# Flamingo block: the residual stream kept with features on partitions, and three queue orders redone

**Profile.** One profiled execution on the slowest core, in us unless ns is written; L12 is line 12 of the kernel. 1 busy time (PEld: TensorE's weight loads), 2 busy tenths in 40 slices (PEclk: granted clock), 3 DMA queues, 4 the chain that ended last, 5 costly groups with the idle time before them and its releaser, 6 DMA issues.

```text
span 1561.1 us, 56985 instructions
## 1 busy us (share of the span) xinstructions
PE 1503.8 (96%) x24322; PEld 1027.7 (66%) x24322; DVE 1319.9 (85%) x2181; ACT 1147.4 (74%) x1938; POOL 1150.5 (74%) x1158
## 2 busy tenths in 40 slices
PE   5779999999999999999999999999999999999986
PEld 4346666666666676676667666666666666666664
DVE  7688888888888888888888888888888888888862
ACT  3467777777777777777777777777777777777762
POOL 4867877878787777778777877878787777878750
PEclk9899999999999999999999999999999999999998
DMA  7011111211131121113111211211131121112111
GB/s 213 1 28 42 39 29 27 53 28 41 46 74 41 28 51 43 41 41 79 28 28 43 64 42 40 67 28 28 47 73 41 41 52 28 28 27 53 28 33 47
DMA packets 50867, 70.67 MB, mean 45 GB/s; under 512 B 9396, under 2 KB 24504, under 8 KB 50616
## 3 DMA queue, kind: packets, MB, share of 16 engines
q1 hardware_dynamic: 48072, 64.41, 17.6%
q10 hardware_dynamic: 2544, 2.62, 0.5%
HBM read 18.77 MB, written 1.05 MB: 13 GB/s over the span
## 4 chain that ended last, share of the span: by engine, by line
PE 92%; DVE 2%; issue 2%; POOL 2%; ACT 2%; DMA 1%; SPq 0%; POOLq 0%; ACTq 0%; DVEq 0%
PE KB L442 33%; PE TQ L456 11%; PE M L522 10%; PE TQ L508 10%; PE SP L478 10%; PE M L557 9%; PE M L571 4%; PE M L533 1%; PE M L542 1%; PE M L421 1%; DMA gates<-in_g_ffn 1%; POOL PB L1046 1%; PE M L534 1%; POOL T L1060 0%; PE SP L344 0%
## 5 line engine op out<-in xcount | busy, mean ns | idle before, releaser
L442 PE MATMUL KB<-Wqkv,YT 128*128 128x512 f32 x1152 | 610.2, 619 | 15.0 <-ACT YT L653 10.7
L1060 POOL TENSOR_TENSOR T<-T 128x512 f32<-128x512 f32 x384 | 480.7, 1274 | 0.8 <-DVE T L887 0.7
L1071 POOL TENSOR_TENSOR T<-T,RN 128x512 f32<-128x512 f32 x384 | 388.6, 1044 | 93.3 <-ACT RN L663 93.3
L884 DVE TENSOR_TENSOR T<-KB,TA 128x512 f32<-128x512 f32 x384 | 261.9, 682 | 101.7 <-ACT SQ L745 97.3
L745 ACT ACTIVATE SQ<-KB 128x512 f32<-128x512 f32 x384 | 229.2, 597 | 103.3 <-PE KB L442 101.2
L898 DVE TENSOR_REDUCE SSQ<-SQ 128x8 f32<-128x512 f32 x384 | 254.9, 675 | 46.5 <-ACT SQ L745 46.5
L887 DVE TENSOR_TENSOR T<-KB,TB 128x512 f32<-128x512 f32 x384 | 260.7, 679 | 0.0
L456 PEld LDWEIGHTS TQ<-ident,T 128*128 128x128 f32 x1536 | 181.7, 142 | 110.7 <-issue 81.5
L442 PEld LDWEIGHTS KB<-Wqkv,YT 128*128 128x128 f32 x1152 | 181.7, 191 | 74.4 <-issue 25.2
L456 PE MATMUL TQ<-ident,T 128*128 128x128 f32 x1536 | 219.9, 276 | 3.9 <-ACT OTS L714 2.4
L478 PEld LDWEIGHTS SP<-KT,QT 64*32 64x32 f32 x12288 | 128.8, 105 | 129.2 <-issue 89.1
(11 more groups left out here) (75 smaller groups left out, 1750.8 us busy)
## 6 DMA issues: line engine op xcount, KB each, us to landing
PW<-PT SPq DMA_DIRECT2D x336, 128.0 KB
Wqkv<-in_L_ffn_Wqkv SPq DMA_DIRECT2D x15, 512.0 KB, 4.7
Wo<-in_L_ffn_Wo SPq DMA_DIRECT2D x6, 512.0 KB, 4.8
PW<-PT SPq DMA_DIRECT2D x48, 64.0 KB
W<-in_L_ffn_W SPq DMA_DIRECT2D x6, 341.0 KB
Wqkv<-in_L_ffn_Wqkv ACTq DMA_DIRECT2D x3, 512.0 KB, 9.3
T<-in_ctx ACTq DMA_DIRECT2D x4, 256.0 KB, 6.3
X<-in_x SPq DMA_DIRECT2D x4, 256.0 KB, 5.8
```

Source lines behind the costliest of these rows:

```text
L442: mm(KB[i % 2][:, :], YT[:, t * P:(t + 1) * P], Wqkv[:, layer(n) % 2, c * CH:(c + 1) * CH], start=True, stop=True).then_inc(chunk_mm, 1)
L884: tt(T1[:, (8 * n + i) % T1S, :].rearrange("p (k d) -> p k d", k=HPC), raw.rearrange("p (k d) -> p k d", k=HPC), wide(TA[:, layer(n):layer ...
L1060: tt(v, v, T2[:, (8 * n + i) % T2S, :], ALU.add).then_inc(added, 1)
L1071: tt(v, v, wide(r.rearrange("p (h a) -> p h a", a=1), 2, DH), ALU.mult).then_inc(qk_ready, 1)
```

**Starting point.**

| what | value |
|---|---|
| time, median of 3 runs | 1561.26 us (1559.97 to 1563.44) |
| profiled execution | 1562.88 us, span 1561.1 us |
| granted TensorE clock | 0.99 of full speed |
| TensorE matmul busy | 1503.8 us (96%) |
| VectorE busy | 1319.9 us (85%) |
| GpSimd busy | 1150.5 us (74%) |
| ScalarE busy | 1147.4 us (74%) |
| chain that ended last, by engine | PE 92%, DVE 2%, issue 2%, POOL 2%, ACT 2%, DMA 1% |

**Task.**

```python
x = x + tanh(g_xattn[0]) * xattn(layernorm(x), ctx)      # once
x = x + tanh(g_ffn[0]) * layers(layernorm(x))            # six layers, below
def shift_tokens(t):                 # upper 64 features come from the token before
    a, s = split(t, 2, -1)
    s = pad(s, ((0, 0), (1, 0), (0, 0)))[:, :-1]
    return concatenate([a, s], -1)
for i in range(6):                   # t: 8 sequences x 256 tokens x 128 features
    t = attn_layer(shift_tokens(t), Wqkv[i], q_scale[i], k_scale[i], Wo[i]) + t
    t = ffn_layer(shift_tokens(t), ln_g[i], ln_b[i], W1[i], b1[i], W2[i], b2[i]) + t
# attn_layer: 16 heads of 64, l2norm and rotary on q and k, windows of 32 that see
#             themselves and the window before, output times Wo
# ffn_layer:  layernorm, W1 (128 -> 682), a * gelu(gate), W2 (341 -> 128)
```

**Modification.** The stream becomes `YF`, features on partitions. The prologue turns it once; the projection and the last product hold the weight matrices as weights and stream 256 tokens, so that their results come out with features on partitions; both shifts of tokens are ScalarE copies one column on. Two transposes (`turn_xs`) turn the shifted stream for the layernorm, whose statistics and normalization read PSUM. At the end the stream is turned back before the last sum, and the output leaves in four parts instead of two. The orders of TensorE, ScalarE, VectorE and GpSimd are rewritten.

```diff
-CHUNKS = [..., (1, 4), (1, 1), (1, 5), (1, 2), (1, 3)]
+CHUNKS = [..., (1, 4), (1, 5), (1, 1), (1, 2), (1, 3)]
-PARTS = [(0, 12), (12, 16)]
+PARTS = [(0, 4), (4, 8), (8, 12), (12, 16)]
-        Y = sb("Y", [P, NB * TILES, D])
+        YF = sb("YF", [P, NB, SEQ])
+        Y = V[:, 2, :, :]...
 # TensorE, prologue
             for b in range(NB + 3):
...
+                turn_y(b - 5)
 # TensorE, the order of a step
             def step(n):
-                project(n - 3, 0); turn_y(n); project(n - 3, 1); qkv(n, 0); turn(n - 1, 0)
-                qkv(n, 1); turn(n - 1, 1); turn(n - 1, 2); qkv(n, 2); turn(n - 1, 3)
-                sims(n - 1, 0, 0); sims(n - 1, 0, 1); turn(n - 1, 4); sims(n - 1, 0, 2)
-                qkv(n, 3); turn(n - 1, 5); qkv(n, 4); sims(n - 1, 0, 3)
-                attend(n - 2, 0, 0); shifted(n - 3); attend(n - 2, 0, 1); ffn_out_mm(n - 4)
-                turn(n - 1, 6); turn(n - 1, 7); qkv(n, 5); sims(n - 1, 1, 0); sims(n - 1, 1, 1)
-                qkv(n, 6); sims(n - 1, 1, 2); sims(n - 1, 1, 3); qkv(n, 7); turn_xn(n - 3)
-                qkv(n, 8); attend(n - 2, 1, 0); ffn_in_mm(n - 3, 0); qkv(n, 9)
-                attend(n - 2, 1, 1, 0); ffn_in_mm(n - 3, 1); attend(n - 2, 1, 1, 1)
-                qkv(n, 10); qkv(n, 11); ffn_in_mm(n - 3, 2)
+                qkv(n - 1, 7); sims(n - 2, 1, 1); sims(n - 2, 1, 2); sims(n - 2, 1, 3)
+                qkv(n - 1, 8); turn_xn(n - 4); qkv(n - 1, 9); ffn_in_mm(n - 4, 0)
+                attend(n - 3, 1, 0); qkv(n - 1, 10); qkv(n - 1, 11); ffn_in_mm(n - 4, 1)
+                attend(n - 3, 1, 1); ffn_in_mm(n - 4, 2); project(n - 3, 0); qkv(n, 0)
+                project(n - 3, 1); turn(n - 1, 0); qkv(n, 1); turn(n - 1, 1); turn(n - 1, 2)
+                qkv(n, 2); turn(n - 1, 3); sims(n - 1, 0, 0); turn(n - 1, 4); qkv(n, 3)
+                sims(n - 1, 0, 1); sims(n - 1, 0, 2); sims(n - 1, 0, 3); qkv(n, 4)
+                turn(n - 1, 5); turn_xs(n - 3); turn(n - 1, 6); ffn_out_mm(n - 4)
+                attend(n - 2, 0, 0); sims(n - 1, 1, 0); attend(n - 2, 0, 1)
+                qkv(n, 5); qkv(n, 6); turn(n - 1, 7)
             def project(m, r):
-                for blk in range(BLK):
-                    last = mm(M0t[:, t, :], OTS[:, blk, t * P:(t + 1) * P], Wo[:, layer(m) % 2, blk, :],
+                for blk in range(4 * r, 4 * r + 4):
+                    last = mm(M0[:, 0:SEQ], Wo[:, layer(m) % 2, blk, :], OTS[:, blk, :],
-            def shifted(q):
...
-                mm(fx, shift[:, :], YC[:, q % 2, :, D // 2:D], start=True, stop=False, skip_group_check=True)
-                mm(fx[:, 1, :], carry[:, :], YC[:, q % 2, 0, D // 2:D], start=False, stop=True,
+            def turn_xs(q):
...
+                for t in range(TILES):
+                    last = tr(M1[:, t * P:(t + 1) * P], XS[:, t * P:(t + 1) * P], ident[:, :])
             def ffn_out_mm(q):
-                for t in range(TILES):
-                    for k in range(len(FC)):
-                        last = mm(M0t[:, t, :], U[0:rows, k, t * P:(t + 1) * P], W2[0:rows, layer(q) % 2, k, :],
+                for k in range(len(FC)):
+                    last = mm(M0[:, 0:SEQ], W2[0:rows, layer(q) % 2, k, :], U[0:rows, k, :],
+            def turn_out(i):
...
+                    last = tr(KB[i % 2][:, k * P:(k + 1) * P], YF[:, b, t * P:(t + 1) * P], ident[:, :])
 # ScalarE (its order is rewritten as well)
             def evac_y(n):
-                f(YT[0:D // 2, :], M1[0:D // 2, 0:SEQ], ACT.Copy)
-                f(YT[D // 2:D, 1:SEQ], M1[D // 2:D, 0:SEQ - 1], ACT.Copy)
+                f(YT[0:D // 2, :], YF[0:D // 2, n % NB, :], ACT.Copy)
+                f(YT[D // 2:D, 1:SEQ], YF[D // 2:D, n % NB, 0:SEQ - 1], ACT.Copy)
-            def low_half(q):
-            def high_half(q):
+            def skew(q):
+                f(XS[0:D // 2, :], YC[0:D // 2, q % 2, :], ACT.Copy)
+                f(XS[D // 2:D, 1:SEQ], YC[D // 2:D, q % 2, 0:SEQ - 1], ACT.Copy)
             def normalize_xs(q):
-                    last = f(XN[:, t, :], XS[:, t, :], ACT.Identity, ...)
+                    last = f(XN[:, t, :], M1[:, t * P:(t + 1) * P], ACT.Identity, ...)
 # VectorE (its order is rewritten as well)
             def stats(q):
-                    last = dve.bn_stats(BS[:, t, :], XS[:, t, :])
+                    last = dve.bn_stats(BS[:, t, :], M1[:, t * P:(t + 1) * P])
             def finish(i):
-                stt(out=Y[:, t0:t1, :], in0=Y[:, t0:t1, :], ...)
+                stt(out=X1[:, t0:t1, :], in0=KB[i % 2]..., ...)
 # GpSimd: scale(n, 1) to scale(n, 5), add(n, 6) and add(n, 7) move past the step's end
```

More of the change, by code:

```diff
@@ L32 @@
 QK_SCALE = 8.0
-CHUNKS = [(0, 0), (0, 1), (0, 2), (0, 3), (1, 0), (0, 4), (0, 5), (1, 4), (1, 1), (1, 5), (1, 2), (1, 3)]
+CHUNKS = [(0, 0), (0, 1), (0, 2), (0, 3), (1, 0), (0, 4), (0, 5), (1, 4), (1, 5), (1, 1), (1, 2), (1, 3)]
 ROPES = [c for c in CHUNKS if c[1] < 4]
+VALUES = [c for c in CHUNKS if c[1] > 3]
 T1S = 12
@@ L39 @@
 SQS = 4
-PARTS = [(0, 12), (12, 16)]
+PARTS = [(0, 4), (4, 8), (8, 12), (12, 16)]
 def flamingo_kernel(nc, x, ctx, g_xattn, g_ffn, wqkv, q_scale, k_scale, wo, ln_g, ln_b, w1, b1, w2, b2,
-                    c_cos, c_sin, c_mask, c_ident, c_shift, c_carry, out):
+                    c_cos, c_sin, c_mask, c_ident, out):
     x_v = x.rearrange("b (t p) d -> p (b t) d", p=P)
@@ L75, in flamingo_kernel @@
         identb = sb("identb", [P, P], BF16)
-        shift = sb("shift", [P, P])
-        carry = sb("carry", [P, P])
         negh = sb("negh", [P, NB * TILES])
@@ L101, in flamingo_kernel @@
         OTS = sb("OTS", [P, BLK, SEQ])
-        YC = sb("YC", [P, 2, TILES, D])
-        XS = sb("XS", [P, TILES, D])
+        YC = sb("YC", [P, 2, SEQ])
+        XS = sb("XS", [P, SEQ])
         XN = sb("XN", [P, TILES, D])
@@ L238, in either, with bank_read @@
                     return
+        def bank_read(eng, n, i):
+            if i < 0:
+                n, i = n - 1, i + len(CHUNKS)
+            if not live(n):
+                return
+            if CHUNKS[i] in ROPES:
+                eng.wait_ge(rope_done, 8 * n + ROPES.index(CHUNKS[i]) + 1)
+            else:
+                eng.wait_ge(v_evac, 4 * n + VALUES.index(CHUNKS[i]) + 1)
         block = es.enter_context(nc.Block())
@@ L358, in mixed, with turn_y @@
                 last.then_inc(f_o, 1)
+            def turn_y(b):
+                if not 0 <= b < NB:
+                    return
+                pe.wait_ge(y_ready, b + 1)
+                after(pe, yf_in, b - 1)
+                for t in range(TILES):
+                    last = tr((M0, M1)[b % 2][:, t * P:(t + 1) * P], Y[:, b * TILES + t, :], ident[:, :])
+                last.then_inc(xt_mm, 1)
             pe.wait_ge(ident_in, 16)
@@ L371, in step @@
             def step(n):
+                qkv(n - 1, 7)
+                sims(n - 2, 1, 1)
+                sims(n - 2, 1, 2)
+                sims(n - 2, 1, 3)
+                qkv(n - 1, 8)
+                turn_xn(n - 4)
+                qkv(n - 1, 9)
+                ffn_in_mm(n - 4, 0)
+                attend(n - 3, 1, 0)
+                qkv(n - 1, 10)
+                qkv(n - 1, 11)
+                ffn_in_mm(n - 4, 1)
+                attend(n - 3, 1, 1)
+                ffn_in_mm(n - 4, 2)
                 project(n - 3, 0)
-                turn_y(n)
+                qkv(n, 0)
                 project(n - 3, 1)
-                qkv(n, 0)
                 turn(n - 1, 0)
@@ L382, in step @@
                 sims(n - 1, 0, 0)
+                turn(n - 1, 4)
+                qkv(n, 3)
                 sims(n - 1, 0, 1)
-                turn(n - 1, 4)
                 sims(n - 1, 0, 2)
-                qkv(n, 3)
+                sims(n - 1, 0, 3)
+                qkv(n, 4)
                 turn(n - 1, 5)
-                qkv(n, 4)
-                sims(n - 1, 0, 3)
+                turn_xs(n - 3)
+                turn(n - 1, 6)
+                ffn_out_mm(n - 4)
                 attend(n - 2, 0, 0)
-                shifted(n - 3)
+                sims(n - 1, 1, 0)
                 attend(n - 2, 0, 1)
-                ffn_out_mm(n - 4)
-                turn(n - 1, 6)
+                qkv(n, 5)
+                qkv(n, 6)
                 turn(n - 1, 7)
[L396 to L419, removed]
-                for t in range(TILES):
-                    last = tr(M1[:, t * P:(t + 1) * P], Y[:, (n % NB) * TILES + t, :], ident[:, :])
-                last.then_inc(xt_mm, 1)
+                if n == 0:
+                    turn_y(6)
+                    turn_y(7)
             def qkv(n, i):
@@ L448, in turn @@
                 pe.wait_ge(qk_ready, 8 * m + g + 1)
[L449 to L454, removed]
+                if g == 0:
+                    tq_free(ot_evac, 2 * (m - 2) + 2)
+                    tq_free(tq_evac, 8 * m + -1)
+                elif g == 1:
+                    tq_free(ot_evac, 2 * (m - 2) + 2)
+                    tq_free(tq_evac, 8 * m + 0)
+                elif g == 2:
```

(189 more changed lines are left out.)

67 lines of the change are left out of this document (24 added, 43 removed).

**After the run.** Faster: a run takes 3.5% less time than it did.

| what | before | after |
|---|---|---|
| time, median of 4 runs | 1561.49 us | 1507.37 us (1506.33 to 1508.99) |
| ratio, 95% interval | | 0.9654 (0.9637 to 0.9670) |
| span of the profiled execution | 1561.1 us | 1504.7 us |
| granted TensorE clock | 0.99 | 0.993 |
| a step without pauses, mark to mark | 30.53 us | 29.12 us |

The change saves 54 us, 3.5%. The mark of a step is the start of the shift matmul before, and of the transposes of the shifted stream (`turn_xs`) after; the fourth step is the first that has one. Between the spans 56.4 us are missing: 5.1 up to the fourth mark, 50.9 in the 45 steps behind it (131.81 to 1504.05 against 126.69 to 1448.02), 0.4 behind those.

The account below looks back on a forecast made before the run. TensorE, busy 96%, bounds the kernel; 0.59 + 0.2 + 0.45, about 1.2 us a step or 59 us, less 4 us for prologue and end gives 1506 us; with 7 us of waits, 1513 us, range 1492 to 1543.

Parts of the forecast that it names:

- The shift matmuls: TensorE's queue: shift and carry matmuls leave, 0.59 us a step including the switch away from attention and back.
- The wider stream with held weights: Projection and last product on TensorE: 256-column passes take projection halves from 3.57 to 3.5 us, together 0.2 us saved.
- Six runs of small attention matmuls a step instead of nine: TensorE's order: a run costs about 0.23 us; two fewer, beside one counted with the shift, give 0.45 us a step.
- Waits: VectorE, busy 85%, would have under 3 us of slack; 0.15 us a step allowed for new waits, 7 us.
- Prologue and end: Prologue gains eight turns and copies of the stream, the end a turn before each store: some 4 us more.
- The strongest way to the other side: New order holds TensorE for VectorE or ScalarE by 1.5 us a step, ending at 1577 us; chance of slower 0.10.

**Why the prediction was right, and which sizes were off.**

The kernel went from 1561.5 to 1507.4 us; forecast were 1513 us. **The main cause is that TensorE's queue, which sets the step without any idle time, became 1.41 us shorter in a step of 30.53 us.** By TensorE's rows 0.71 us of it are the q, k and v chunks, the scores and the attention, which are the same matmuls in an order with six runs of small attention matmuls a step instead of nine; 0.59 are the shift and carry matmuls, 0.17 the wider stream, and 0.06 went back in the other rows. That mechanism was forecast, at 1.24 us before waits. The sizes of its parts were partly off: 0.17 us a step too little in the queue and 0.14 too little in pauses cancelled, so that the mean step, 1.12 us shorter where 1.09 were forecast, came out this close by luck.

- **The shift matmuls, forecast 0.59 us a step.** Their rows were 0.59 us, and all of it left the queue. Alone they are worth less: put back by themselves into the changed kernel, two matmuls of their shapes cost 0.45 us a step and 18 us in all, at a place between full-height matmuls; left out alone of the old kernel they gave 0.42 us and 16 us, not the 28 that 0.59 us make in 48 steps. There about 0.17 us of the 0.59 had covered the wait of the second attention run for the first. In the new order a score run stands between the two and covers that wait instead: the attention's rows did not grow (3.26 us against 3.42).
- **The wider stream with held weights, forecast 0.2 us a step. This step of the prediction failed.** With 128 columns at a time put back alone the kernel took 1504.1 us, no more than the changed one, and the unpaused step differs by 0.05 us (29.17 against 29.12). The rows of the projection and the last product differ by 0.16 us, near the forecast, but the queue without idle time that the forecast assumed is not quite that behind them: the turns of q and k (transposes on TensorE) then wait for GpSimd, and took 1.02 us in the changed kernel against 0.91 with the narrow passes. TensorE's time went nearly by the columns streamed (3.57 us against 3.45 for the projection), and 45 us more of weight loads did not lengthen the kernel. The forecast also read 1.60 us for the old last product, which is the length of a row that overlaps the next; from start to start it was 1.44 and fell to 1.39, not from 1.60 to 1.4.
- **Six runs of small attention matmuls a step instead of nine, forecast 0.45 us for two runs saved, beside one that was counted with the shift matmuls.** This term was too small: the rows of chunks, scores and attention lost 0.71 us. Breaking two of the runs again cost 42 us (30.03 us a step), breaking three 71 us (30.80 us, slower than the old kernel). TensorE's own share was 0.57 and 0.79 us a step, 0.22 for a broken score run and 0.35 for a broken attention run where 0.23 was forecast for either; the rest were new waits, for GpSimd's scaling of q and k and for ScalarE's mask copy. So the runs saved are the largest part of the gain. Waits avoided are little of it: in the old kernel's steady stretch TensorE never stood idle for over 0.1 us, and the one delay that its rows show, a chunk that took 0.96 us where others in such a place took 0.86, is 0.10 of the 0.71.
- **Waits, allowed 0.15 us a step and put down to VectorE.** It was 0.29 us (mean step 29.41 against 29.12), and not VectorE, whose slack by the forecast's own figures was about 3.3 us, not under 3. TensorE stopped inside runs of small matmuls or just behind them with no engine named, and each of the 14 pauses of 0.15 us and longer ended 1.2 to 1.5 us after a load of instructions had landed; they add up to 8.2 of the 12.7 us that the longer steps cost. The Trainium skill, "Runtime: NRT & Kernel Launch", section "Instruction fetch mechanics", says that an engine's sequencer fetches its program in 16 KiB blocks over its own DMA queue, and that the cost of crossing a block is "mostly hidden". The trace agrees on the blocks (184 loads, 3.01 MB), and on "mostly" as far as 151 of the 165 loads of the steady stretch have no such pause behind them, but the others were dear. In ten of the 14 cases transfers, mostly of attention weights, kept the DMA engines busy for over half of the microsecond before the load landed, against 24 of the 151. With the narrower passes, 3.98 loads a step instead of 3.81, the pauses moved into other steps. That the load is what holds TensorE, and that busy DMA engines make it late, is argued from these coincidences; no run moved a load or a transfer.
- **Prologue and end, forecast 4 us longer.** TensorE reached the feed-forward part of the fourth step 5.1 us earlier. In the old kernel the second and third step waited 4.2 and 4.9 us for the attention's input, which was a turn by TensorE and a copy out of its bank; from the stored, already turned stream the copy was there in time, and TensorE waited 2.7 and 3.3 us for VectorE. From 30 us on to that point the granted clock was 0.92 before and 0.95 after; its part in the 5.1 us was not told apart. The end behind the steps differed by 0.4 us.

The strongest way to the other side, a new order that holds TensorE for another engine by 1.5 us a step, did not come with this order. It was real, though: moving three pieces of work by one or two places each made the kernel 71 us slower, and the chain that ended last then ran over ScalarE, VectorE and GpSimd for 46% of the span.

**What to carry to other kernels.**

When one engine's queue has no idle time, price a change by what it takes out of that queue, and read the price from start to start of the neighbours, but ask what the removed piece was covering. Change the order and the work together only with the loops through the other engines in view: moving pieces by one or two places cost up to 71 us here, with not one matmul added. Streaming 256 columns instead of 128 for each held weight gained 0.05 us a step here: the rows shrank by 0.16, and a wait for another engine behind them took most of it back.

**What the runs showed of the hardware.**

A run of small matmuls (64 rows) cost TensorE 0.22 to 0.35 us beside its matmuls when full-height matmuls stood on both sides. Part of the price lies in the neighbours: a q, k or v chunk of two matmuls took 0.86 us between full-height matmuls and 0.95 or 0.96 with a small run on one side in the changed kernel, and 1.06 between two small runs in the old one. Not expected were the pauses at instruction loads: 0.15 to 1.31 us long, and all but one of the 53 inside a run of small matmuls or just behind one. The number of 16 KB loads in a step does not decide it alone: with 3.81 the changed kernel had 14 pauses, the same kernel with three runs broken again, where TensorE waits for other engines, only one; with 3.98 thirty steps on end had none. In the old kernel, with 4.00 loads a step, the steady stretch had no pause at all.
